# Joining the wave and query projections of layer 1's attention, with biases as products of 128 rows

**Profiler page.** The page is one execution under the profiler, slowest core; times in us unless marked ns, Lnnn a source line. Parts: engine busy times, 40 slices in busy tenths (PEclk is TensorE's granted clock), DMA queues, the critical chain, the costliest instruction groups (busy, mean ns, idle before and its releaser), DMA issues. The chain is left out here.

```text
span 9207.4 us, 169655 instructions
## 1 busy us (share of the span) xinstructions
PE 6754.3 (73%) x52410; PEld 4727.3 (51%) x52473; DVE 5928.3 (64%) x15320; ACT 3958.7 (43%) x11055; POOL 2251.7 (24%) x2952
## 2 busy tenths in 40 slices
PE   6989998999777779672440003777789788879998
PEld 3656776666566657431310002566556477755555
DVE  6774554666566678668748885577368734346665
ACT  5774554333344534432150000677568644432322
POOL 5862221000011222100006662355056400000000
PEclk9998999999655589786665555777899978889999
DMA  1000000222000000000030001000000000012223
GB/s 34 0 5 14 13 13 29 93 88 90 23 0 0 0 16 8 8 0 0 12 112 0 0 0 37 4 0 0 5 3 0 16 0 0 0 58 89 86 87 90
DMA packets 202917, 237.84 MB, mean 26 GB/s; under 512 B 52858, under 2 KB 116800, under 8 KB 201792
## 3 DMA queue, kind: packets, MB, share of 16 engines
q1 hardware_dynamic: 202398, 232.65, 8.4%
q10 hardware_dynamic: 290, 2.59, 0.1%
HBM read 205.75 MB, written 25.17 MB: 25 GB/s over the span
## 5 line engine op out<-in xcount | busy, mean ns | idle before, releaser
L2073 ACT ACTIVATE L_ffn_act<-L_ffn_g 128x512 f32<-128x512 f32 x608 | 363.8, 598 | 1201.6 <-PE L_ffn_u L2139 1171.0
L2137 PE MATMUL L_ffn_g<-L_ffn_xT,L_ffn_w_g 128*128 128x512 f32 x1344 | 708.5, 609 | 78.1 <-DVE L_ffn_hid L1976 77.1
L2096 PEld LDWEIGHTS L_ffn_y<-L_ffn_w_d,L_ffn_hid 128*128 128x128 f32 x4864 | 631.3, 192 | 247.1 <-issue 246.1
L3436 PE MATMUL L_attn_out_y<-L_attn_out_w_o,L_attn_out_ot 128*128 128x128 f32 x128 | 50.9, 502 | 894.6 <-ACT L_attn_out_ot L3425 894.6
L1971 DVE TENSOR_TENSOR L_ffn_act<-L_ffn_act,L_ffn_u 128x512 f32<-128x512 f32 x576 | 395.9, 687 | 418.4 <-ACT L_ffn_act L2073 372.2
L2096 PE MATMUL L_ffn_y<-L_ffn_w_d,L_ffn_hid 128*128 128x128 f32 x4864 | 643.4, 275 | 0.0
L2139 PE MATMUL L_ffn_u<-L_ffn_xT,L_ffn_w_u 128*128 128x512 f32 x1216 | 622.3, 593 | 0.0
L3704 POOL TENSOR_TENSOR L_attn_A<-L_attn_E,L_attn_flag 128x1024 f32<-128x1024 f32 x64 | 151.4, 2366 | 1540.5 <-ACT L_attn_E L3755 1525.2
L3436 PEld LDWEIGHTS L_attn_out_y<-L_attn_out_w_o,L_attn_out_ot 128*128 128x128 f32 x128 | 32.0, 310 | 910.5 <-ACT L_attn_out_ot L3425 896.3
L1976 DVE TENSOR_TENSOR L_ffn_hid<-L_ffn_act,L_ffn_wb 128x512 f32<-128x512 f32 x576 | 398.5, 692 | 34.2 <-DVE L_ffn_act L1971 3.6
L2994 ACT ACTIVATE L_xattn_E<-L_xattn_ring,L_xattn_top 128x128 f32<-128x128 f32 x1024 | 362.2, 379 | 90.4 <-DVE L_xattn_top L2892 90.4
(11 more groups left out here) (659 smaller groups left out, 18819.1 us busy)
## 6 DMA issues: line engine op xcount, KB each, us to landing
L_ffn_wb<-L_ffn_scratch SPq DMA_DIRECT2D x1024, 128.0 KB, 2.9
L_ffn_wb<-L_ffn_scratch SPq DMA_DIRECT2D x256, 64.0 KB, 2.0
L_xattn_kraw<-in_ctx_slots SPq DMA_DIRECT2D x64, 77.0 KB, 2.4
L_xattn_vmain<-in_ctx SPq DMA_DIRECT2D x128, 32.0 KB
L_xattn_vrest<-in_ctx SPq DMA_DIRECT2D x256, 6.5 KB
L_xattn_rzd<-L_xattn_rz SPq DMA_DIRECT2D x64, 64.0 KB, 1.9
L_attn_scratch_q<-L_attn_in_conv_q SPq DMA_DIRECT2D x16, 256.0 KB, 2.4
L_attn_scratch_k<-L_attn_in_conv_k SPq DMA_DIRECT2D x16, 256.0 KB, 2.8
```

Of the source, the lines that this page charges most:

```text
L2073: act.activation(act_t[j][:, :], gp[j][:, :], ACT.Silu).then_inc(s["act_ready"], 1)
L2096: last = pe.matmul(yp[:, t, :], hid[j][:, t * P:(t + 1) * P], w["w_d"][:, k, :], start=(k == 0 and t == 0), stop=(gated and k == NCHK - 1) ...
L2137: last = pe.matmul(gp[j][:, :], w["w_g"][:, k, :], xT[p][:, :], start=True, stop=True)
```

**Timings so far.**

- time, median of 3: 9187.45 us
- the profiled execution's own time: 9209.18 us
- its span: 9207.4 us
- mean granted TensorE clock: 0.812
- PE (TensorE matmul) busy: 6754.3 us, 73%
- DVE (VectorE) busy: 5928.3 us, 64%
- ACT (ScalarE) busy: 3958.7 us, 43%
- POOL (GpSimd) busy: 2251.7 us, 24%

**Computes.**

```python
wp = silu(x @ w_wave + b_wave).reshape(b, l, 3, H)          # H = 8: 24 columns
freq = sigmoid(wp[:, :, 0, :]) * 15 + 1                     # phase and decay likewise from wp
q = silu(x @ w_query + b_query).reshape(b, l, H, POS)       # POS = 16: 128 columns
...
qk = einsum('blhd,d->blh', q, key_weight)
scores = qk[..., None] * rel * SCALE                        # over 33 sampled positions
attn = softmax(scores) * env * mask
attn = attn / (attn.sum(-1) + 1e-08)
out = einsum('blhsd,blhs->blhd', values, attn).reshape(b, l, c)
out = out * sigmoid(silu(out @ w_se1 + b_se1) @ w_se2 + b_se2)
return silu(out @ w_out)
```

**Patch.** The two weight matrices become one matrix w_z of 152 columns, and the two biases one matrix b_z of 128 rows of which the first holds the bias and the others are zero. The bias product takes first_row as its weights, a 128 x 128 matrix with ones in its first row and zeros below, which other stages already have in memory, in place of one row of ones. The result zz lies in two PSUM banks with two items each; zw and zq are views of it. Tanh and the two silu products run once per bank.

```diff
--- before.py
+++ after.py
@@ -3474,9 +3474,11 @@
     LINKS = 51
     with ExitStack() as ctx:
         st = Stage(nc, ctx, tag)
-        names = ["w_wave", "b_wave", "w_query", "b_query", "kw", "w_se1", "b_se1", "w_se2", "b_se2", "w_out"]
+        names = ["w_z", "b_z", "kw", "w_se1", "b_se1", "w_se2", "b_se2", "w_out"]
         w = {n: st.sb(n, list(dram[f"{tag}_{n}"].shape)) for n in names}
         tab = st.sb("tables", list(dram["wave_tables"].shape))
+        first_row = st.sb("first_row_s", [P, P])
+        WZ = W3 + P
         grid, absgrid, J = tab[:, 0:NS], tab[:, NS:2 * NS], tab[:, 2 * NS:2 * NS + P]
         cent, half_less, A3, B3 = (tab[:, 2 * NS + P + a:2 * NS + P + b] for a, b in ((0, 1), (1, 2), (2, 5), (5, 8)))
         hb1, hb2 = st.sb("half_b_se1", [P // 4, 1]), st.sb("half_b_se2", [P, 1])
@@ -3501,8 +3503,8 @@
         s1, s1t = st.sb("s1", [P // 4, NT]), st.sb("s1t", [P // 4, NT])
         s2t, yt = st.sb("s2t", [P, NT]), st.sb("yt", [P, T, P])
         bn, mv = st.sb("bn", [P, T, 6]), st.sb("mv", [P, T, 2])
-        misc, zw, zq, op, s1p = st.ps("misc", [P, NT]), st.ps("zw", [P, T, W3]), st.ps("zq", [P, T, P]), \
-            st.ps("op", [P, T, P]), st.ps("s1p", [P // 4, NT])
+        misc, zz, op = st.ps("misc", [P, NT]), st.ps("zz", [P, 2, BANK]), st.ps("op", [P, T, P])
+        s1p = st.ps("s1p", [P // 4, NT])
         yp = st.ps("yp", [P, T, P])
         ptp = [st.ps(f"ptp{a}", [P, 4, P]) for a in range(2)]
         s = {n: st.sem(n) for n in (
@@ -3510,13 +3512,19 @@
             "e1_ready", "e1_exp", "dist_ready", "E_ready", "A_ready", "at_done", "at_ready", "pv_done",
             "o_ready", "ot_done", "ot_ready", "s1_done", "s1_ready", "s1_used", "s2_done", "s2_ready", "g_ready",
             "y_done", "yt_ready", "vec_step", "first_step", "last_step")}
-        n_loads = 16 * (len(names) + 1)
+        n_loads = 16 * (len(names) + 2)
         block = ctx.enter_context(nc.Block())
 
         def count(m, per=1, extra=1):
 
             i, at = m
             return at * per + extra if i is None else i * (2 * per) + (at * per + extra)
+
+        joint = zz[:, :, 0:2 * WZ].rearrange("p b (t c) -> p b t c", t=2)
+        zw, zq = ([joint[:, b, :, lo:hi] for b in range(2)] for lo, hi in ((0, W3), (W3, WZ)))
+
+        def banked(a, b):
+            return a[:, 2 * b:2 * b + 2, :]
 
         def after(m):
             return (m[0], m[1] + 1)
@@ -3534,6 +3542,7 @@
             for n in names:
                 sp.dma_start(w[n][tuple(slice(None) for _ in w[n].shape)], dram[f"{tag}_{n}"]).then_inc(s["loaded"], 16)
             sp.dma_start(tab[:, :], dram["wave_tables"]).then_inc(s["loaded"], 16)
+            sp.dma_start(first_row[:, :], dram["first_row"]).then_inc(s["loaded"], 16)
             sp.wait_ge(s["loaded"], n_loads)
 
         @block.vector
@@ -3563,9 +3572,12 @@
 
                 dve.wait_ge(s["th_ready"], count(m))
 
-                dve.scalar_tensor_tensor(flat(wave), flat(th_w), 1.0, zw[:, :, :].rearrange("p a b -> p (a b)"),
-                                         ALU.add, ALU.mult).then_inc(s["wave_ready"], 1)
-                stt(flat(th_q), flat(th_q), 1.0, zq[:, :, :].rearrange("p a b -> p (a b)"), ALU.add, ALU.mult)
+                for b in range(2):
+                    last = dve.scalar_tensor_tensor(banked(wave, b), banked(th_w, b), 1.0, zw[b], ALU.add, ALU.mult)
+                last.then_inc(s["wave_ready"], 1)
+                for b in range(2):
+                    last = dve.scalar_tensor_tensor(banked(th_q, b), banked(th_q, b), 1.0, zq[b], ALU.add, ALU.mult)
+                link(last)
                 q = flat(th_q).rearrange("p (x d) -> p x d", d=PD)
                 tt(q, q, spread(w["kw"][:, :], 1, T * H), ALU.mult)
                 link(dve.tensor_reduce(flat(qk), q, AX.X, ALU.add))
@@ -3731,8 +3743,10 @@
                     act.activation(xT[:, :], misc[:, :], ACT.Copy).then_inc(s["xt_ready"], 1)
                 if part == 2:
                     act.wait_ge(s["z_done"], count(m))
-                    act.activation(th_w[:, :, :], zw[:, :, :], ACT.Tanh, scale=0.5)
-                    act.activation(th_q[:, :, :], zq[:, :, :], ACT.Tanh, scale=0.5).then_inc(s["th_ready"], 1)
+                    for b in range(2):
+                        act.activation(banked(th_w, b), zw[b], ACT.Tanh, scale=0.5)
+                        last = act.activation(banked(th_q, b), zq[b], ACT.Tanh, scale=0.5)
+                    last.then_inc(s["th_ready"], 1)
 
             def waves(m):
                 act.wait_ge(s["wave_ready"], count(m))
@@ -3828,10 +3842,9 @@
                 if part == 1:
                     pe.wait_ge(s["xt_ready"], count(m))
                     for t in range(T):
-                        mm(zw[:, t, :], xT[:, t * P:(t + 1) * P], w["w_wave"][:, :], stop=False)
-                        mm(zw[:, t, :], core.ones[0:1, :], w["b_wave"][0:1, :], start=False)
-                        mm(zq[:, t, :], xT[:, t * P:(t + 1) * P], w["w_query"][:, :], stop=False)
-                        last = mm(zq[:, t, :], core.ones[0:1, :], w["b_query"][0:1, :], start=False)
+                        dst = joint[:, t // 2, t % 2, :]
+                        mm(dst, xT[:, t * P:(t + 1) * P], w["w_z"][:, :], stop=False)
+                        last = mm(dst, first_row[:, :], w["b_z"][:, :], start=False)
                     last.then_inc(s["z_done"], 1)
 
             def turn(m, t):
@@ -4004,9 +4017,11 @@
     a["wave_tables"] = np.concatenate(
         [np.tile(np.concatenate([grid, np.abs(grid), tok]), (P, 1)), tok[:, None], 0.5 - tok[:, None],
          np.tile(np.float32([7.5 / 8, 2.0, 4.75 / 8, 8.5, 0.0, 5.25]), (P, 1))], axis=1).astype(np.float32)
-    for n in ("w_wave", "w_query", "w_se1", "w_se2", "w_out"):
+    for n in ("w_se1", "w_se2", "w_out"):
         a[t + n] = x[t + n]
-    a[t + "b_wave"], a[t + "b_query"] = x[t + "b_wave"][None], x[t + "b_query"][None]
+    a[t + "w_z"] = np.concatenate([x[t + "w_wave"], x[t + "w_query"]], axis=1)
+    bias = np.concatenate([x[t + "b_wave"], x[t + "b_query"]])[None]
+    a[t + "b_z"] = np.concatenate([bias, np.zeros((P - 1, bias.shape[1]), np.float32)])
     a[t + "b_se1"], a[t + "b_se2"] = x[t + "b_se1"][:, None], x[t + "b_se2"][:, None]
     a[t + "kw"] = np.tile(x[t + "key_weight"], (P, 1))
```

**Outcome.** Change in run time: -0.96%.

The time falls from 9187.44 us to 9098.03 us (medians of 4 runs each), a ratio of 0.9904 with a 95% interval of 0.9882 to 0.9925. The profiled execution took 9120.8 us.

The account below looks back on a forecast made before the run. The prediction took the wave-attention stage to be bound by a chain waiting for TensorE's projections: 5.7 us earlier less 0.3 for tanh, 5.4 us times 16, or 87 us, plus about a microsecond from loads, giving 9100 us, range 9083 to 9128.

Parts of the forecast that it names:

- That the projections lie on the path that sets the stage's end: Wave-attention tiles: tanh, exponentials, GpSimd's product and last transposes hang on the projections' end, so nearly all of 5.7 us counts.
- That the old passes were slow because 128-row and one-row weights alternate: Projections zw, zq: alternating weight heights taken to explain 0.32 us a pass against the output projection's 0.26.
- The rival that the pace stays tied to the change of rows: Projections: 0.40 us a pass, gain only 3.5 us a tile, time 9131 us; no chance of its own given.
- The sizes: Per tile: 16 new passes take 4.5 us, TensorE finishes about 5.7 us earlier, tanh costs 0.3, leaving 5.4.
- The two extra pieces of tanh: ScalarE in each wave-attention tile: splitting tanh per bank costs perhaps 0.3 us.
- the sum: Wave-attention stage: 5.4 us a tile times 16 tiles, or 87 us gained.
- That less work would at worst keep TensorE's clock low: Stages behind wave attention: lower clock lasts longer, returning all 87 us, leaving about 9210 us; slower had 0.02.

**Why the prediction was right.**

What the change is worth is a matter of one place: layer 1's attention, where in each of 16 tiles ScalarE, VectorE and GpSimd waited for TensorE's projections. **The projections fell from 10.23 us a tile to 3.77 us on average (3.55 to 3.60 in eight tiles of the loop, 4.01 in seven), and ScalarE's waits for them fell by 91.0 us in sum; the stage fell by 90.7 us and the time by 89.4 us.** Two causes, measured apart, share in it: half the passes, and an end to the alternation of 128-row and one-row weights. (A pass is one matmul of the trace.) With the bias products alone made 128 rows high the projections fell by 3.40 us a tile, with the joining alone by 3.76.

- *That the projections lie on the path that sets the stage's end.* Right. ScalarE's waits and the stage fell by the same amount, and from tile to tile the stage took 52.2 us before, where the clock stayed low, and 45.8 and 46.4 us in turn after. VectorE still waits 2.35 us before the attended output, so its extra instructions fitted into its slack.
- *That the old passes were slow because 128-row and one-row weights alternate.* Assumed then, shown since. With the bias products alone made 128 rows high, the same 32 passes took 6.83 us. With the joining alone 16 passes took 6.47 us, with 0.30 us of idle time in front of the weight load at each of 8 changes of rows; with the same products ordered for 4 changes, 5.20 us. Without any change of rows 16 passes at the same clock take 4.05 us. The rival that the pace stays tied to the change of rows, at 0.40 us a pass and 9131 us, is close to what the joining alone gave: 0.404 us a pass and 9136.0 us. The full change avoids it because its weights all have 128 rows. The Trainium skill, "TensorEngine Tiling (Array Packing)", section Key Properties, says that changing the tiling mode drains TensorE; the 0.12 to 0.30 us lost at each change of row count would fit that, though the traces don't show the mode itself.
- *The sizes.* The pace was put at 4.5 us for 16 passes, from 128-column passes scaled by columns, and is 0.253 x 16 = 4.05 us at the lower clock. The two extra pieces of tanh were put at 0.3 us and cost 0.09: the four take 0.72 us until the exponentials where the two took 0.63. That ScalarE starts later, 0.33 us (eight tiles) or 0.50 us (seven) behind the next work's weight load where it was 0.11 us, wasn't in the sum; both together come to 0.31 or 0.48 us. The gain was 90.7 / 16 = 5.7 us a tile against 5.4 forecast (16 x 5.4 are 86.4 us, not quite the 87 stated).
- *That less work would at worst keep TensorE's clock low.* This step failed in its direction: the granted clock rose, from 0.50 to 0.55 in one and the same stretch of the stage. (As stated it didn't add up either: to return all 87 us would leave 9187 us, not about 9210.) Transposes, value products and projections now follow each other without gaps, and then TensorE runs at 2.4 GHz for a while: in eight tiles from the last four passes of the projections on, in seven only from the transposes behind them. This wasn't in the sum, and added little: 4.05 - 3.77 = 0.28 us a tile. Against it stands a loss: four tiles of the kernel before had the higher clock ahead of the projections and took 50.1 to 50.6 us in place of 52.2, about 7 us in all, and the new rises don't fall there. So the clock explains none of the 90.7 us on balance.

The forecast was 9100 us, and 9098.03 us was measured. Part of the closeness is luck. The projections gave 6.46 us a tile where 5.7 was forecast, so a tile gained about 6.1 us after ScalarE's later start, some 98 us over 16; the clock rises that the old kernel had, for which the sum had no term, took about 7 us of that back. The stages behind gave back 5.7 us in the profiled executions, which is no more than the difference of one run from another.

The two parts of the change overlap. The 128-row biases alone shorten the projections by 3.40 us a tile and the joining alone by 3.76, but both together by 6.18 (10.23 - 4.05, at the same clock): the old products lost 3.4 us to 16 changes of rows, the joined ones only 2.4 us to 8.

**What to carry to other kernels.**

Look for idle time in front of weight loads that is put down to "issue" in the middle of a run of products: where a product with one row of weights stands between products with 128, pad its weights to 128 rows, or order the products so that equal row counts stand together; each change cost 0.30 us here after a product of 128 or 152 columns. The idle row isn't the whole cost (0.22 us of idle time for 0.30 us lost after 128 columns, none shown for 0.12 us after 24), so compare the pace with that of a run without changes. Where weight loads are what paces a run (0.213 us a pass for 24 and for 128 columns alike, at 1.2 GHz), join matrices that share the same stationary operand: 152 columns cost 0.253 us a pass. And read the value of such a saving from the waits of the other engines at that place, times its count, not from TensorE's busy share, which stayed at 73%.

**What the runs showed that was not expected.**

The granted clock rose in every tile behind the first only when the projections had lost both their extra passes and their gaps. Over the 720 us from 2440 to 3160 the windows view gives a granted clock of 0.51 for the kernel before and 0.55 for the changed one, 0.51 with the joining alone and 0.50 with half the changes of rows. The 128-row biases alone gave 0.54, though their projections took 6.83 us at the lower clock in all tiles. There a tile took 49.1 us, and 46.9 to 47.5 in the six tiles in which the clock rose ahead of the projections (0.62 over the 14 us before them); a rise behind them, in the transposes, was worth nothing (49.06 us in a tile with one, 49.07 in a tile with none). So a rise pays only where the work that it covers is waited for. The rises saved that kernel about 11 us and the kernel before about 7, so some 4 of the 53.0 us by which its stage fell are the clock's.

The times of the three experiments fell by 11 to 17 us less than the changed stage did in their traces. The cause of that stays open.
